# A transformer layer with pairwise expert queues: new TensorE orders, a sum moved to GpSimd, and a block stage written out

## The edit

On PE, one step of the attention stage has another order: the running count for the queue places (`ps_pos`) comes first, then the output projection (`ps_z`), then the shared expert's two products (`ps_sa`, `ps_sb`), then the transpositions of `x1g`. `ps_sa` and `ps_sb` now raise the semaphore one each, and ACT's tanh waits for the first alone. The three weighted values `pv` of a group, which PE summed by transposing all three into the same bank (12 transpositions a group), are now summed by POOL with two additions of 128x512, and PE transposes the sum (4 a group). In the block stage PE transposes the next block ahead of the first products of the block before, and the loops of all five engines are written out.

```diff
         def over_blocks(eng, body, last):
-            steps(eng, body, RING3, RING3, BLOCKS // RING3 * RING3, last)
+            for t in range(last):
+                body(t, t % RING3)
...
+        def summed(g):
+            return W * done(g)
...
-            steps(sp, fetch, RING3, 2 * RING3, BLOCKS // RING3 * RING3, BLOCKS)
+            for b in range(BLOCKS):
+                fetch(b, b % RING3)
...
                     ins.then_inc(s_pv, 1)
+                    for j in range(1, W):
+                        apart(pool, summed(g))
+                        pool.wait_ge(s_pv, summed(g) - W + j)
+                        pool.tensor_tensor(pv[:, 0], pv[:, 0], pv[:, j], ALU.add).then_inc(s_pv, 1)
...
+                dve.wait_ge(s_shmm, 2 * done(h, 1))
                 dve.scalar_tensor_tensor(sh_hT[:].rearrange("p g d -> p (g d)"), sh_u[:], 0.5, ps_sb,
...
-                wait(dve, s_pv, done(g - 1))
+                wait(dve, s_pv, summed(g - 1) - W + 1)
...
-                    act.wait_ge(s_shmm, done(g, 1))
+                    act.wait_ge(s_shmm, 2 * done(g, 1) - 1)
                     act.activation(sh_t[:], ps_sa, ACT.Tanh, scale=0.5).then_inc(s_sht, 1)
...
-                    wait(act, s_pv, done(g - 3))
+                    wait(act, s_pv, summed(g - 3))
...
 # PE, one step of the attention stage: the order before was sa/sb (t-8), z (t-5), x1 turned (t-7), pos (t-8)
+                g, rg = t - 8, (r - 8) % RING      # ps_pos first
...
+                g, rg = t - 5, (r - 5) % RING      # then ps_z
...
+                g, rg = t - 8, (r - 8) % RING      # then ps_sa, ps_sb
...
+                    pe.matmul(ps_sa, wall[:, E, 0], turned, start=True, stop=True).then_inc(s_shmm, 1)
+                    pe.matmul(ps_sb, wall[:, E, 1], turned, start=True, stop=True).then_inc(s_shmm, 1)
+                g, rg = t - 7, (r - 7) % RING      # then x1g turned
...
                 g, rg = t - 3, (r - 3) % RING
                 if runs(g):
-                    pe.wait_ge(s_pv, done(g))
+                    pe.wait_ge(s_pv, summed(g))
                     wait(pe, s_at, done(g - 1))
                     for i in range(G):
-                        for j in range(W):
-                            mm = turn(ps_t1[:, i], pv[:, j, i], i == 0 and j == 0, j == W - 1)
+                        mm = pe.transpose(ps_t1[:, i], pv[:, 0, i], ident)
                     mm.then_inc(s_atmm, 1)
...
 # PE, block stage
             def body(t, r):
+                b, rb = t, r
+                if has(b):
+                    pe.wait_ge(s_xs[rb], ring_count(b, rb, RING3, 16))
+                    wait(pe, s_xsT, upto(b - 2))
+                    pe.transpose(ps_x[rb % 2][:, 0], xs[:, rb, 0:D], ident).then_inc(s_xst, 1)
                 b, rb = t - 1, (r - 1) % RING3
...
                     pe.matmul(ps_h[q][:, 2:4], xsT[:, q], up(eb), start=True, stop=True, skip_group_check=True).then_inc(s_hmm, 1)
-                b, rb = t, r
-                if has(b):
-                    pe.wait_ge(s_xs[rb], ring_count(b, rb, RING3, 16))
-                    wait(pe, s_xsT, upto(b - 2))
-                    pe.transpose(ps_x[rb % 2][:, 0], xs[:, rb, 0:D], ident).then_inc(s_xst, 1)
```

More of the change, by code:

```diff
@@ L1092, in body @@
                 if runs(g, 1):
[L1094 to L1119, removed]
                     pe.wait_ge(s_hot, done(g, 1))
@@ L1134, in body @@
                     add(ps_pos, tri[:], now, True).then_inc(s_pos, 1)
+                g, rg = t - 5, (r - 5) % RING
+                if runs(g, 1):
+                    pe.wait_ge(s_yT, done(g, 1))
+                    bias(ps_z[:], 4, D, G)
+                    for i in range(G):
+                        mm = add(ps_z[:, i], yT[:, rg % 2, i], wo, True)
+                    mm.then_inc(s_z, 1)
+                g, rg = t - 8, (r - 8) % RING
+                if runs(g, 1):
+                    if isinstance(g, int) and g == 1:
+                        pe.wait_ge(s_wx, 16)
+                    pe.wait_ge(s_x1T, done(g, 1))
+                    wait(pe, s_kv, done(t - 2))
+                    wait(pe, s_shid, done(g - 1, 1))
+                    turned = x1T[:, rg % 2].rearrange("p g d -> p (g d)")
+                    pe.matmul(ps_sa, wall[:, E, 0], turned, start=True, stop=True).then_inc(s_shmm, 1)
+                    pe.matmul(ps_sb, wall[:, E, 1], turned, start=True, stop=True).then_inc(s_shmm, 1)
+                g, rg = t - 7, (r - 7) % RING
+                if runs(g, 1):
+                    pe.wait_ge(s_x1, done(g, 1))
+                    wait(pe, s_xT, done(t - 1))
+                    wait(pe, s_topi, done(g - 1, 1))
+                    for i in range(G):
+                        mm = pe.transpose(ps_t0[:, i], x1g[:, rg, i, 0:D], ident)
+                    mm.then_inc(s_x1t, 1)
                 g, rg = t - 3, (r - 3) % RING
                 if runs(g):
-                    pe.wait_ge(s_pv, done(g))
+                    pe.wait_ge(s_pv, summed(g))
                     wait(pe, s_at, done(g - 1))
                     for i in range(G):
-                        for j in range(W):
-                            mm = turn(ps_t1[:, i], pv[:, j, i], i == 0 and j == 0, j == W - 1)
+                        mm = pe.transpose(ps_t1[:, i], pv[:, 0, i], ident)
                     mm.then_inc(s_atmm, 1)
```

## What the kernel has to compute

```python
def attention(x):                                  # 16 heads of 8, windows of 3 positions
    x = layer_norm(x, g1, b1)
    q, k, v = x @ Wq + bq, x @ Wk + bk, x @ Wv + bv
    out_f = local_attn(windows(q, False), windows(k, False), windows(v, False))[:, :, 1, :]
    out_r = local_attn(windows(q, True), windows(k, True), windows(v, True))[:, :, 1, :]
    out = concatenate([out_f, out_r], axis=2) @ Wfb + bfb
    out = layer_norm(out + x, g2, b2)
    return gelu(out @ Wo + bo)

def experts(x):                                    # 8 experts, the best 2 of each row, 1 shared
    scores = softmax(x @ gate_w.T)
    top_scores, sel = top_k(scores, 2)
    out = (silu(x @ w1s) * (x @ w3s)) @ w2s
    for each of a row's two experts e with score s:
        out += (silu(s * x @ w1[e]) * (s * x @ w3[e])) @ w2[e]
    return out

x = layernorm(x + attention(x))
x = layernorm(x + experts(x))
```

## Baseline

| What | Value |
|---|---|
| Profiled execution, its own time and its span | 541.16 us, 539.3 us |
| PE busy | 445.9 us (83%) |
| DVE busy | 365.8 us (68%) |
| ACT busy | 322.0 us (60%) |
| POOL busy | 255.7 us (47%) |
| Chain that ended last: PE, issue, DVE, ACT, SP's queue, POOL | 57%, 8%, 7%, 7%, 4%, 3% |
| Attention stage and plan, until the first transposition of a block | 0 to 324.9 us |
| Block stage | 324.9 us to the end |

### Its profile

One profiled execution on the slowest core, in us unless ns is written; L12 is line 12 of the kernel. 1 busy time (PEld: TensorE's weight loads), 2 busy tenths in 40 slices (PEclk: granted clock), 3 DMA queues, 4 the chain that ended last, 5 costly groups with the idle time before them and its releaser, 6 DMA issues.

```text
span 539.3 us, 11737 instructions
## 1 busy us (share of the span) xinstructions
PE 445.9 (83%) x2710; PEld 345.0 (64%) x2711; DVE 365.8 (68%) x1589; ACT 322.0 (60%) x824; POOL 255.7 (47%) x261
## 2 busy tenths in 40 slices
PE   2678888898888889997876677989989899999940
PEld 0455777686777767876645435767777677777730
DVE  4374787789888888798545722666777677777750
ACT  0445599988888888875767303545545455455510
POOL 2022344326456655466336440456557556566662
PEclk9789999999999999997979787999999999999975
DMA  6321011112221110121112154444332333333100
GB/s 191 119 80 40 21 39 41 41 40 80 80 80 63 64 44 27 57 70 40 41 40 71 59 178 121 135 135 127 96 101 83 96 93 86 98 90 94 49 0 1
DMA packets 28930, 40.56 MB, mean 75 GB/s; under 512 B 5402, under 2 KB 21542, under 8 KB 28762
## 3 DMA queue, kind: packets, MB, share of 16 engines
q1 hardware_dynamic: 21866, 26.43, 16.9%
q0 software_dynamic: 6016, 12.74, 6.7%
q10 hardware_dynamic: 1008, 0.93, 0.5%
HBM read 23.50 MB, written 18.41 MB: 78 GB/s over the span
## 4 chain that ended last, share of the span: by engine, by line
PE 57%; issue 8%; DVE 7%; ACT 7%; SPq 4%; POOL 3%; DMA 1%; POOLq 0%; DVEq 0%; ACTq 0%
PE ps_kv L1207 9%; PE ps_kv L1208 6%; PE ps_y L1045 5%; PE ps_kv L1150 4%; PE ps_z L1045 3%; PE ps_kv L1100 3%; PE ps_z L1166 2%; PE ps_kv L1101 2%; POOL out L511 2%; PE ps_t L1158 2%; PE ps_q L1045 2%; PE ps_y L1221 2%; DVE ln_mv L735 2%; PE ps_y L1220 2%; PE ps_t L1213 2%
## 5 line engine op out<-in xcount | busy, mean ns | idle before, releaser
L511 POOL DMA_INDIRECT out<-xs x92 | 91.6, 996 | 68.3 <-DVE xs L870 46.8
L482 POOL TENSOR_TENSOR pv<-kv,prob 128x512 f32<-128x512 f32 x51 | 53.9, 1083 | 116.4 <-DVE prob L693 116.4
L1014 ACT ACTIVATE xsT<-ps_t 128x128 f32<-128x128 f32 x92 | 25.6, 278 | 104.8 <-PE ps_t L1213 104.8
L471 POOL DMA_INDIRECT queue_dram<-x1g,slot x64 | 62.8, 982 | 26.9 <-issue 17.6
L1207 PE MATMUL ps_kv<-wall,xsT 128*128 x184 | 64.9, 435 | 12.3 <-issue 8.1
L837 DVE SCALAR_TENSOR_TENSOR hid<-ps_kv,xs,silu 128x128 f32<-128x128 f32 x184 | 56.0, 346 | 19.3 <-ACT silu L1021 13.7
L1021 ACT ACTIVATE silu<-ps_kv,xs 128x128 f32<-128x128 f32 x184 | 57.1, 366 | 0.7 <-PE ps_kv L1208 0.7
L1208 PE MATMUL ps_kv<-wall,xsT 128*128 x184 | 55.7, 385 | 0.0
L1207 PEld LDWEIGHTS ps_kv<-wall,xsT 128*128 128x128 f32 x184 | 28.0, 192 | 32.1 <-issue 31.8
L1150 PE MATMUL ps_kv<-packed,xT 128*128 128x256 f32 x136 | 35.0, 403 | 14.8 <-DVE sh_hT L674 13.1
L1150 PEld LDWEIGHTS ps_kv<-packed,xT 128*128 128x128 f32 x136 | 26.0, 201 | 20.7 <-issue 15.0
(11 more groups left out here) (164 smaller groups left out, 1084.6 us busy)
## 6 DMA issues: line engine op xcount, KB each, us to landing
xs<-queue_dram SPq DMA_DIRECT2D x92, 130.0 KB, 2.1
x_both<-in_L_attn_input_feature SPq DMA_DIRECT2D x31, 256.0 KB, 2.8
queue_dram<-pad SPq DMA_DIRECT2D x22, 130.0 KB, 2.0
wall<-in_experts SPq DMA_DIRECT2D x1, 1728.0 KB, 11.1
out<-xs POOLq DMA_INDIRECT x92, 2.3
queue_dram<-x1g,slot POOLq DMA_INDIRECT x64, 2.6
queue_dram<-pad ACTq DMA_DIRECT2D x7, 130.0 KB, 3.0
packed<-in_packed SPq DMA_DIRECT2D x1, 674.5 KB, 4.0
```

The costliest lines, as they stand in the source:

```text
L471: pool.indirect_dma_start(queue_dram, bass.IndirectOffsetOnAxis(ap=slot[:, rg, i:i + 1], axis=0), x1g[:, rg, i], None).then_inc(s_queue[rg ...
L482: ins = pool.tensor_tensor(pv[:, j].rearrange("p g (h d) -> p g h d", h=HEADS), kv[:, G * rg + j:G * rg + j + G, 1].rearrange("p g (h d) - ...
L511: pool.indirect_dma_start(out_rows, bass.IndirectOffsetOnAxis(ap=xs[:, k, WHERE:WHERE + 1].bitcast(U32), axis=0), xs[:, k, D:2 * D], None, ...
```

## Timing with the edit

The kernel now needs 1.7% more time.

The changed kernel took 548.27 us (median of 4 runs, 543.62 to 550.15) against 538.39 us for the kernel before (four runs): a ratio of 1.017, 95% interval 1.0103 to 1.0237. It is slower. The profiled execution took 547.79 us, its span is 546.0 us.

A forecast was written before the change was run, and what follows sets the result against it. A PE-DVE loop was taken to set the pace in the middle attention steps, POOL in the block stage. Gains of 11 + 1.5 + 4.1, about 16.5 us, gave 522.5 us, range 514 to 531.

The forecast's parts named there:

- that uses up the slack, so it costs little: Attention steps: POOL's sum, ready at 165.3, comes near 167.6; PE wanted it at 166.7; hidden rows come about then.
- priced the additions at 2.1 us or more a group: POOL's two additions in attention: at least 2.1 us a group, from three same-shape multiplications taking 3.14 us.
- a gain of 1 or 2 us from the eight transpositions saved: PE in attention steps outside the nine: dropping eight transpositions, about 1 us a step, brings perhaps 1 or 2 us.
- The slow rival of the forecast: Additions land undiminished in 17 groups, 2.1 to 2.8 us each, and written-out code starves an engine: about 547 us; slower 0.07.
- The count first in PE's order: Middle attention steps: DVE loses its 1.23 us wait, PE's products start about 1.2 us sooner in nine steps: 11 us.
- POOL sets the pace there: Block stage: POOL starts one power every 7.96 us without wait; PE's order and missing loop edges don't shorten its work.
- only 4.1 us of its wait for DVE could go: Block stage: POOL's wait for DVE, 27.0 us less the 22.91 before the first batch, leaves 4.1 us to gain.

## Looking back

### Why the prediction was wrong

I forecast 522.5 us; it took 548.27.

**The main cause is the sum on POOL, and what it costs while the pipeline fills.** With everything else of the change kept and PE summing again, the kernel took 532.11 us: the sum turns a gain of 1.3% into a loss of 1.7%, some 16 us of the median. In the profiled executions it is 12.4 us of span, 10.5 of them while the pipeline fills, in the first six gaps between DVE's score products, one for each group of rows (73.8 us against 63.3). There the additions of 1.27 us each stand in a cycle, shown in the chain of waits: probabilities, POOL's products, POOL's sum, PE's transposition, the key and value products behind it in PE's order, their eviction, the next probabilities. PE waited 16.2 us for the sum between 20 and 100 us; without it, it waited 4.1 us for POOL's products. Where PE stood longer, its clock was lower: the granted clock from 30 to 60 us was 0.83 of full speed against 0.94 before (means between its two levels, 1.2 and 2.4 GHz), and the key and value products behind the first sum took 3.62 us instead of 2.22. With those products moved ahead of the transposition, and POOL still adding, the second and third gaps fell by 6.3 us together, to those of before: there PE's order is what closed the cycle. That edit made another cycle from the fourth gap on and took 551.97 us, so it is not shown that the 10.5 us can be had back that way, nor that the order explains all of them.

**The step that failed: "that uses up the slack, so it costs little", taken from a filled step and used for all 17 groups.** The forecast priced the additions at 2.1 us or more a group beside a filled step of 15.4 us, where PE has other work. They took 1.27 us each, 2.5 us a group; the profile before had that price, as POOL added two full 128x512 operands in 1273 ns (`r`). For filled steps the reading held: with or without the sum, gaps 7 to 10 are 56.1 and 55.8 us. For the filling it promised a gain of 1 or 2 us from the eight transpositions saved. There PE had nothing else to do in that place, and the additions, less what PE saved, came out as 10.5 us in six gaps. The slow rival of the forecast, an undiminished cost, came nearest for these groups. Its time of 547 us was near by luck: it charged all 17 groups and blamed starving code too, and its terms, 17 times 2.1 to 2.8 us, would add 36 to 48 us and not the 24.5 between 522.5 and 547.

**The count first in PE's order: the mechanism was right, the size wrong.** DVE's wait for the queue places went, PE's wait for the hidden rows fell from 13.1 to 4.2 us (3.47 of them at the stall told next), and in the eight gaps from the seventh on that no stall touches (7 to 10 and 13 to 16) the steps shortened by 6.6 us together, where 11 was forecast for nine steps. The new orders alone measured 532.33 us, a ratio of 0.986.

**A stall that the forecast didn't have.** At the second turn of its attention loop DVE stood for 4.07 us, before 0.28, and behind it PE waited 3.47 us and then had a granted clock of 0.63 of full speed from 176 to 190 us; the two gaps there took 36.4 us instead of 30.9. The wait that DVE's loop got with the split semaphore (one rise for each of the shared expert's two products) makes it: undoing the split in the changed kernel brought 0.28 us back, and adding one met wait to the kernel before gave 3.90 us and 543.51 us. Writing out the block stage doesn't: with its loops put back the stall was 3.89 us. The traces show more instruction transfers on one queue around the stall (five against one for the kernel before with and without the wait), so that DVE fetches its loop again is likely; that the length of the loop decides it is inferred from two kernels. The Trainium skill says in "Runtime: NRT & Kernel Launch", Instruction fetch mechanics, that a taken branch to a target outside the two pages held forces a fetch before execution goes on. The traces agree with it in the stall of 3.8 to 4.1 us at a turn of the loop; where its target lay, no trace shows. Undoing the split did not make the kernel faster (548.94 us): the two gaps gave back 6.9 us, but other gaps grew by 2.5 us and the emptying of the pipeline by 5.4. Of these, 3.4 us are PE's longer waits behind ACT's tanh, which again waited for both products; the rest stays open.

**The block stage was seen rightly, and gave less.** It was forecast that POOL sets the pace there and that only 4.1 us of its wait for DVE could go; 1.5 us went (214.4 to 212.9 us), as POOL still waits 2.7 us behind the first batch. With the loops put back and PE's new order kept it took 214.8 us, so the order alone gained nothing there.

### What to carry to other kernels

Price a move between engines in the filling of a pipeline as well as in its filled steps: where few groups are in flight, in-order engines can close a cycle that the filled steps hide, and an engine that is half idle on average is then on the critical path. Before work is hung behind a slower engine, look at what stands behind its consumer in the consumer's own order, and whether that feeds the slower engine's next input. A wait that was always met was not free in this loop: see how long each turn's first instruction stood.

### What the hardware showed unexpectedly

One more met wait in DVE's loop turned 0.28 us at its second turn into 3.8 to 4.1 us, in six kernels of six that had it; the two without it stood 0.28 us.

DVE's subtraction of two SBUF tensors (`dif`) took 1.21 us beside one of POOL's additions, and 0.36 us in the kernel before. It was so twice while the pipeline fills (1.21 and 1.22 us); the next three in the same kernel, with no addition beside them, took 0.36 us. The first ended at 39.11 us, just after the additions:

```profile
36.30 2.61 POOL L496 TENSOR_TENSOR pv<-pv 128x512 f32<-128x512 f32 x2
...
37.90 1.21 DVE L598 TENSOR_TENSOR dif<-sc,smax 128x192 f32<-128x192 f32 x1
```

The Trainium skill has this in "SBUF — State Buffer", Who interferes with whom: a DVE instruction with two SBUF inputs contends with a GpSimd instruction that reads SBUF. It cost nothing here, as the exponential that needs `dif` started only at 44.44 us, behind the key and value products.
